# A gated delta rule stage that leaves its queries unnormalised and folds their squares into the output norm, on eight cores

## The chip, the cores and the metric

The program runs on all eight cores of one Trainium2 chip, two dies of four cores each. Every core runs the same instructions on its own part of the batch. The time is the device time of the slowest core, in microseconds (us). The engines of a core are TensorE (PE in the profile; its weight loads are PEld), VectorE (DVE), ScalarE (ACT), GpSimd (POOL) and SyncE (SP), which here only starts transfers. Each engine works through its own instructions in order and waits on semaphores where it needs another.

## What is computed

The reference is a chain of four blocks of a recurrent network. Only one part of the second block matters here, the gated delta rule, which runs beside the block's packed 4-bit MLP:

```python
def l2_norm(t):
    return t / jnp.sqrt(jnp.sum(t * t, axis=-1, keepdims=True) + EPS)      # EPS = 1e-6

def rms_norm(t, w):
    var = jnp.mean(t * t, axis=-1, keepdims=True)
    return t * jax.lax.rsqrt(var + EPS) * w

query, key = (l2_norm(query), l2_norm(key))        # 8 heads of 128, each serves two value heads
...
def step(Sm, inp):
    q_t, k_t, v_t, b_t, a_t = inp
    Sm = Sm * a_t[..., None, None]
    kv = jnp.einsum('bhk,bhkv->bhv', k_t, Sm)
    u = (v_t - kv) * b_t[..., None]
    Sm = Sm + k_t[..., None] * u[:, :, None, :]
    o = jnp.einsum('bhk,bhkv->bhv', q_t, Sm)
    return (Sm, o)
...
ctx = rms_norm(ctx, rms_w)                         # over the 128 values of a head
return gate * ctx @ w_out.T
```

An output `o` is linear in its query. If the query isn't divided by its norm n, the output is n times as large, and so is the root of its mean square; only the small constant EPS in the output norm has to be scaled with n squared. That is the identity on which the change stands.

## The kernel before

The stage handles the 16 value heads in four groups of four (`for gi in range(NG)`), in each engine's program the same loop. A group has two query heads and two key heads, four value heads, and 512 tokens in four chunks of 128 (`CH` = 4). `qkv` holds the group's projections by feature: tiles 0 and 1 are keys, 2 and 3 queries, 4 to 7 values.

In a group, PE projects (`project`), ACT copies the result out of PSUM with the first tap of the convolution (`tap`), DVE adds the three other taps (`conv`, L1590), ACT applies SiLU (`silu`). ACT squares the queries (`square`, L1231), PE sums the squares over the features with a matmul of ones (`squares`, L960), ACT takes ln and exp of the sums, and DVE multiplies the queries by it (`norm`, L1820). Keys aren't multiplied; their norms go into small rates per token (`key_sums`, `key_norms`, `value_rates` at L1814).

Each chunk needs the inverse of a triangular 128x128 matrix for each head. `inverse(pair, middle, beside)` builds it for two chunks at once in seven doubling steps s = 0 to 6: PE transposes (L908, L920) and multiplies (L924, L934), DVE masks (L1639) and subtracts (L1653), ACT copies. `middle` and `beside` are the hooks into which the other work of the group is written by hand: into pair 0 the projections of the values and the matrices of chunks 2 and 3, into pair 1 the MLP and the recurrence over chunks 0 and 1 (`key_state` L1035, `query_state` L1045, `solve` L1055, `read_and_grow`). After it comes the recurrence over chunks 2 and 3, and with it `out_norm` (L1075: PE sums the squared outputs, from `osq`), `out`, and the first projections of the next group. So the order around the change is one written out by hand for each engine; nothing schedules it.

POOL has a list of its own in each group: it cuts matrices to their triangle (`lower` L1450, `upper` L1456), copies the columns that PE multiplies by (`first_columns` L1479, `dr_Lc`), multiplies the queries by their decay (`decayed_queries` L1465) and unpacks six units of the next group's MLP weights (`finish_unit` L226 to L236, four f32 operations of 128x512 each and a cast; `take_unit` L205 and L206 on DVE and `unpack_unit` L215 to L217 on ACT feed it). In the first group it first waits for the tensor `dr_crow` and finishes two units of that group, and two more behind `decayed_queries`.

`build_a` (DVE) makes a chunk's query matrix and ends with L1625, which raises the decay `G` of the chunk to a floor; POOL's `decayed_queries` waits for that (`g`). The state is set to zero by DVE at the start of a group (L1583).

## Time and profile before

| | us |
|---|---|
| median of three runs (888.0 to 889.77) | 888.43 |
| the profiled execution | 888.8 |
| its span on its slowest core (core 6) | 887.1 |
| spans of the other cores | 882.0 to 885.9 |
| delta rule and MLP stage, in that span | about 149 to 640 |

All cores show a granted TensorE clock of 0.951 to 0.957 of full speed, and the two dies are alike. Over the span PE is busy 88%, DVE 73%, ACT 54%, POOL 32%. The four groups of the stage start to start take some 140, 115.3, 115.3 and 120 us (the first includes the start of the stage, the last its end). In the timeline rows further down an instruction group is shown with its start, its busy time, and in brackets how long its engine had been idle and who released it. Matmuls overlap, so the busy time of a PE row is a little longer than from its start to the next row's start.

### The profile page before, as it was taken

Reading aid. Unit: us, or ns where it says so; the run is one execution under the profiler, and the core shown is the slowest. Engines: PE = TensorE matmul, PEld = TensorE weight load, DVE = VectorE, ACT = ScalarE, POOL = GpSimd, SP = SyncE. Lnnn points to the kernel's source line nnn. Section 1 sums busy time; section 2 is a strip of 40 time slices with the busy share of each in tenths; the row PEclk is TensorE's granted clock in tenths of the full one; section 3 lists DMA queues with packets and bytes.
Section 4 is the critical chain, followed back from the end, with each engine's and each line's share of the span. In section 5 each row is a group of like instructions: output and inputs, shape, how many; then the busy total and the mean of one; then the engine's idle time right before and its main releaser. Section 6 shows DMA issues by size and latency. Waiting matters only on the chain. (4 is left out here: it accounts for less than half of the span.)

```text
span 887.1 us, 12452 instructions; the slowest of 8 cores (882.0 to 887.1 us)
## 1 busy us (share of the span) xinstructions
PE 777.6 (88%) x4067; PEld 587.8 (66%) x4067; DVE 643.5 (73%) x1449; ACT 478.8 (54%) x964; POOL 283.1 (32%) x354
## 2 busy tenths in 40 slices
PE   3779976379899998999989999899698999899998
PEld 1334434256797767977669876698466887667777
DVE  5999987778777986779876698755535666568862
ACT  3766623866458664587645686533333343445551
POOL 0164420547757463555545545400110000000000
PEclk9989996789999999999999999999898999799999
DMA  6100004000100103001020030000199200300000
GB/s 164 61 1 0 1 0 126 25 0 25 72 25 1 48 1 97 25 1 48 1 96 24 1 105 1 0 2 1 29 378 296 110 1 1 107 1 0 1 2 12
DMA packets 17439, 41.99 MB, mean 47 GB/s; under 512 B 7392, under 2 KB 8960, under 8 KB 15328
## 3 DMA queue, kind: packets, MB, share of 16 engines
q1 hardware_dynamic: 15712, 30.86, 11.7%
q0 software_dynamic: 1664, 10.34, 3.3%
q8 instruction: 33, 0.54, 0.2%
q14 instruction: 30, 0.25, 0.1%
HBM read 36.67 MB, written 0.26 MB: 42 GB/s over the span
## 5 line engine op out<-in xcount | busy, mean ns | idle before, releaser
L1590 DVE SCALAR_TENSOR_TENSOR dr_qkv<-bank,dr_cw,dr_qkv 128x511 f32<-128x511 f32 (+2 forms) x96 | 71.2, 746 | 2.0
L1298 ACT ACTIVATE dr_X<-bank 128x256 f32<-128x256 f32 x96 | 35.9, 385 | 52.3 <-PE bank L920 52.1
L934 PEld LDWEIGHTS bank<-dr_W,dr_X 128*128 128x128 f32 x384 | 49.2, 191 | 22.0 <-DVE dr_W L1639 16.4
L865 PE MATMUL bank<-xn_fm,dr_wq 128*128 128x512 f32 x128 | 62.9, 616 | 0.0
L515 POOL TENSOR_TENSOR ma_dbx<-ma_u,ma_b_row 128x512 f32<-128x512 f32 x32 | 43.1, 1352 | 53.2 <-DVE ma_h L617 34.7
L934 PE MATMUL bank<-dr_W,dr_X 128*128 128x128 f32 x384 | 52.0, 278 | 7.9 <-DVE dr_W L1639 7.9
L1479 POOL COPY dr_Lc<-dr_L 128x256 f32<-128x256 f32 x96 | 53.6, 608 | 0.0
L1985 PE MATMUL bank<-e_part,e_w 128*128 128x512 f32 (+1 forms) x200 | 52.7, 407 | 0.4 <-DVE shared L2178 0.4
L334 PE MATMUL bank<-ma_hc,ident 128*128 128x512 f32 x64 | 36.3, 653 | 12.0 <-DVE ma_hc L582 12.0
L617 DVE TENSOR_TENSOR_SCAN ma_h<-ma_da,ma_dbx 128x512 f32<-128x512 f32 x32 | 45.6, 1424 | 1.5 <-POOL ma_dbx L515 0.4
L1653 DVE TENSOR_TENSOR dr_Yb<-dr_Ya,bank 128x256 f32<-128x256 f32 x48 | 20.3, 422 | 32.2 <-PE bank L934 31.7
L1985 PEld LDWEIGHTS bank<-e_part,e_w 128*128 128x128 f32 (+1 forms) x200 | 36.8, 192 | 8.9 <-DVE shared L2178 1.3
L2073 ACT ACTIVATE e_hp<-shared 128x512 fp32r<-128x512 f32 (+1 forms) x25 | 15.8, 633 | 47.6 <-DVE shared L2178 47.6
L1639 DVE TENSOR_TENSOR dr_W<-bank,dr_same 128x256 f32<-128x256 f32 x96 | 37.4, 417 | 4.2 <-PE bank L924 3.1
L2432 POOL MEMSET mla_wv<- 128x512 f32 x1 | 0.5, 526 | 112.0 <-POOLq L49 112.0
L865 PEld LDWEIGHTS bank<-xn_fm,dr_wq 128*128 128x128 f32 x128 | 23.5, 199 | 17.5 <-issue 17.1
L2175 DVE TENSOR_TENSOR shared<-shared,bank 128x512 f32<-128x512 f32 (+1 forms) x25 | 17.2, 688 | 24.4 <-PE bank L1985 23.2
L972 PE MATMUL bank<-xn_fm,nv_wgt 128*128 128x256 f32 x128 | 34.3, 393 | 0.0
L972 PE MATMUL bank<-xn_fm,nv_wup 128*128 128x256 f32 x128 | 34.2, 391 | 0.0
L1450 POOL TENSOR_SCALAR_AFFINE_SELECT dr_L<-dr_L 128x512 f32<-128x512 f32 x16 | 10.6, 663 | 73.7 <-DVE dr_L L1608 73.7
L2011 PE MATMUL bank<-e_w,e_hp 128*128 128x256 f32 (+1 forms) x200 | 32.0, 304 | 1.0 <-DVE e_hp L2127 1.0
L1085 PE MATMUL bank<-dr_wo,dr_o 128*128 128x256 f32 x128 | 30.7, 383 | 2.3 <-DVE dr_o L1748 1.2
(404 smaller groups left out, 2218.1 us busy)
## 6 DMA issues: line engine op xcount, KB each, us to landing
e_w<-in_e_w POOLq DMA_DIRECT2D x4, 1328.0 KB, 18.8
dr_wq<-in_dr_wq SPq DMA_DIRECT2D x4, 1024.0 KB, 5.7
e_w<-in_e_w POOLq DMA_DIRECT2D x1, 2560.0 KB, 27.1
e_w<-in_e_w SPq DMA_DIRECT2D x1, 2048.0 KB, 13.8
dr_wg<-in_dr_wg SPq DMA_DIRECT2D x4, 512.0 KB, 6.6
dr_wo<-in_dr_wo SPq DMA_DIRECT2D x4, 512.0 KB, 4.3
mla_wo<-in_mla_wo SPq DMA_DIRECT2D x1, 2048.0 KB, 11.6
mla_wqn<-in_mla_wqn SPq DMA_DIRECT2D x1, 1536.0 KB, 7.2
```

The costliest lines, as they stand in the source:

```text
L334: pe.matmul(y_ps[k][:], ident[:], hc[:, i % 4, :], start=(n == 0), stop=(n == NS - 1)).then_inc(sig["y_used"], 1)
L515: pool.tensor_tensor(dbx[:, i % 4, :], u[:, k, :], b_row[:, n % 3, :], ALU.mult).then_inc(sig["dbx"], 1)
L617: dve.tensor_tensor_scan(h[:, i % 2, :], da[:, i % DA, :], dbx[:, i % 4, :], 0.0, ALU.mult, ALU.add).then_inc(sig["h"], 1)
L865: last = pe.matmul(ps[TILE[i]][:], wq[:, k, i * P:(i + 1) * P], xn_fm[:, k, :], start=(k == 0), stop=(k == K2 - 1))
L934: last = pe.matmul(ps[WB[j]][:, HW + q * P:HW + (q + 1) * P], X[:, j, q, :], W[:, j, of_pair(q)], start=True, stop=True)
L972: last = pe.matmul(ps[MLP][:, n * HS:(n + 1) * HS], w_[:, gi % 2, k, f * P:(f + 1) * P], xn_fm[:, k, z_ * HS:(z_ + 1) * HS], start=(k == 0 ...
L1298: act.activation(X[:, j].rearrange("p q n -> p (q n)"), ps[XB[j]][:, 0:HW], ACT.Copy).then_inc(sig["xt"], 1)
L1479: pool.tensor_copy(Lc[:, j, s - 1, :].rearrange("p (h n b) -> p h n b", h=HG, n=1 << s), L[:, c].rearrange("p h (b two n) -> p h two n b", ...
L1590: ins = dve.scalar_tensor_tensor(out=qkv[:, i, n:], in0=ps[TILE[i]][:, 0:S - n], scalar=cw[:, i, 3 - n:4 - n], in1=qkv[:, i, n:], op0=ALU. ...
L1639: dve.tensor_tensor(blocks(W[:, j]), blocks(ps[WB[j]][:, 0:HW]), bc(same[s - 1][:], 2, 1 << s), ALU.mult).then_inc(sig["w"], 1)
L1985: last = pe.matmul(ps[2 * (u % 2) + n][0:rows(u), :], l, r, start=(i == 0), stop=(i == len(terms) - 1))
L2011: last = pe.matmul(half_bank(4, t), part_, w2[0:rows(u), u, :], start=(u == 0 and t % 2 == 0 and n == 0), stop=(u == NU - 1 and n == 1), s ...
```

## The change

Queries stay as SiLU leaves them. `square`, `squares`, the two ln and two exp over whole tiles, and `norm` go. In their place, once the decayed queries are made and all products with the raw queries are done, ACT squares both query tiles in place, scaled by a constant (`query_squares`, one operation of 128x1024, after the second gelu of pair 1, for all groups). For each chunk POOL adds them to the squared outputs in `osq` (`with_query`, one operation of 128x512), and PE's `out_norm` waits for that sum (`osum`) instead of for `osq`. Before, `sq` and `osq` were one tensor.

The rest is moves. DVE's four floors L1625 go from the ends of `build_a` to the middle of step 5 of pair 0 (`floors`). `value_rates` goes from the middle of step 6 to beside step 1. POOL sets the state to zero, before `lower(0)`. `key_state(0)` waits only for the first three value chunks, and `query_state(0)` for the fourth. In the first group `conv(2)` and `conv(3)` come before `rows_of_sums`, which makes `dr_crow`; ACT applies SiLU between the taps and to the queries ahead of the keys' copies, `first_halves` comes first of all; PE computes the two key Gram matrices ahead of the decay rows.

```diff
                     def query_state(c):
                         pe.wait_ge(sig["qg"], at("qg", c + 1))
-                        if c >= 1:
+                        if c == 0:
+                            pe.wait_ge(sig["vt"], at("vt", CH))
+                        else:
                             pe.wait_ge(sig["o1"], at("o1", c))
...
                     def out_norm(c):
-                        pe.wait_ge(sig["osq"], at("osq", c + 1))
+                        pe.wait_ge(sig["osum"], at("osum", c + 1))
                         pe.matmul(ps[OSS[c]][:], ones[:], osq[:, c % 2, :], start=True, stop=True).then_inc(sig["oss"], 1)
...
-                    gram(0, False).then_inc(sig["kk_ps"], 1)
-                    squares(2)
-                    pe.wait_ge(sig["kt"], at("kt", 1))
-                    gram(1, False).then_inc(sig["kk_ps"], 1)
-                    squares(3)
...
+                    def query_squares():
+                        act.wait_ge(sig["qg"], at("qg", CH))
+                        act.wait_ge(sig["kk_ps"], at("kk_ps", CH))
+                        both = qkv[:, KG:QK, :].rearrange("p k n -> p (k n)")
+                        act.activation(both, both, ACT.Square, scale=P * EPS ** 0.5).then_inc(sig["qq"], 1)
...
-                    for i in range(KG, QK):
-                        act.wait_ge(sig["ss"], at("ss", i - KG + 1))
-                        st.mark(act.activation(ps[TILE[i]][:], ps[TILE[i]][:], ACT.Ln, bias=eps[:, 0:1]))
-                    st.wait()
-                    for i in range(KG, QK):
-                        act.activation(ps[TILE[i]][:], ps[TILE[i]][:], ACT.Exp, scale=-0.5, bias=qb[:, 0:1]).then_inc(sig["rn"], 1)
...
+                    def with_query(c):
+                        pool.wait_ge(sig["osq"], at("osq", c + 1))
+                        pool.wait_ge(sig["qq"], at("qq", 1))
+                        four = osq[:, c % 2, :].rearrange("p (k two n) -> p k two n", k=KG, two=2)
+                        pool.tensor_tensor(four, four, bc(qkv[:, KG:QK, c * P:(c + 1) * P], 2, 2), ALU.add).then_inc(sig["osum"], 1)
+                    if gi:
+                        pool.wait_ge(sig["qs"], at("qs", 0))
+                        pool.wait_ge(sig["s"], at("s", 0))
+                    pool.memset(state[:], 0.0).then_inc(sig["s"], 1)
...
-                    if gi + 1 < NG:
-                        for u in range(NU):
+                    for u in range(NU):
+                        if gi + 1 < NG:
                             finish_unit(pool, packed, gi + 1, u)
+                        if u in (1, 2, 3, 4):
+                            with_query(u - 1)
...
                         conv(0)
                         conv(1)
+                        conv(2)
+                        conv(3)
                         rows_of_sums()
                         decay_of_start()
-                        conv(2)
-                        conv(3)
```

POOL's list in a group that has a next one, where the weight units are finished. `nv_wup` and `nv_wdn` are weights, `shared` the unpacked parts. Before:

```order
63 L236 TENSOR_TENSOR nv_wup<-nv_wup,shared 128x512
64 L226 CAST nv_wdn<-nv_m 128x512
65 L229 TENSOR_TENSOR nv_wdn<-nv_wdn,shared 128x512
66 L231 TENSOR_TENSOR nv_wdn<-nv_wdn,shared 128x512
67 L232 TENSOR_TENSOR shared<-shared 128x512
68 L236 TENSOR_TENSOR nv_wdn<-nv_wdn,shared 128x512
69 L226 CAST nv_wdn<-nv_m 128x512
```

and after:

```order
66 L236 TENSOR_TENSOR nv_wup<-nv_wup,shared 128x512
67 L1476 TENSOR_TENSOR dr_osq<-dr_osq,dr_qkv 128x512
68 L226 CAST nv_wdn<-nv_m 128x512
69 L229 TENSOR_TENSOR nv_wdn<-nv_wdn,shared 128x512
70 L231 TENSOR_TENSOR nv_wdn<-nv_wdn,shared 128x512
71 L232 TENSOR_TENSOR shared<-shared 128x512
72 L236 TENSOR_TENSOR nv_wdn<-nv_wdn,shared 128x512
73 L1476 TENSOR_TENSOR dr_osq<-dr_osq,dr_qkv 128x512
74 L226 CAST nv_wdn<-nv_m 128x512
```

The sum for chunk 2 stands behind unit 3 (of 0 to 5), that for chunk 3 behind unit 4.

DVE in steps 5 and 6 of pair 0, a steady group. `dr_W` is masked by L1639 (L1642 after), `dr_Yb<-dr_Ya` and `dr_Y<-dr_Yb` are the subtractions, L1590 the convolutions. Before:

```order
403 L1639 TENSOR_TENSOR dr_W<-bank,dr_same 128x256 x2
404 L1653 TENSOR_TENSOR dr_Yb<-dr_Ya,bank 128x8x32 x2
...
408 L1639 TENSOR_TENSOR dr_W<-bank,dr_same 128x256 x2
409 L1814 TENSOR_TENSOR dr_be_all<-dr_be_all,dr_kr 128x16
410 L1590 SCALAR_TENSOR_TENSOR dr_qkv<-bank,dr_cw,dr_qkv 128x511
411 L1590 SCALAR_TENSOR_TENSOR dr_qkv<-bank,dr_cw,dr_qkv 128x510
412 L1653 TENSOR_TENSOR dr_Y<-dr_Yb,bank 128x4x64 x2
```

and after:

```order
393 L1642 TENSOR_TENSOR dr_W<-bank,dr_same 128x256 x2
394 L1628 TENSOR_SCALAR dr_G<-dr_G 128x512 x4
395 L1656 TENSOR_TENSOR dr_Yb<-dr_Ya,bank 128x8x32 x2
...
399 L1642 TENSOR_TENSOR dr_W<-bank,dr_same 128x256 x2
400 L1590 SCALAR_TENSOR_TENSOR dr_qkv<-bank,dr_cw,dr_qkv 128x511
401 L1590 SCALAR_TENSOR_TENSOR dr_qkv<-bank,dr_cw,dr_qkv 128x510
402 L1656 TENSOR_TENSOR dr_Y<-dr_Yb,bank 128x4x64 x2
```

The four floors now stand between the masks and the subtractions of step 5, and the small product with `dr_be_all` has left step 6 (it is beside step 1).

## Rows read from the trace of the kernel before

**Rows 1.** Waits of TensorE (PE) in 150 to 640 us: engine, written tensor, line <- who released it: us in total, times, longest us

```profile
PE bank L960 <- ACT dr_sq L1231: 8.6, 1, 8.6
PE bank L908 <- DVE dr_Y L1653: 8.1, 4, 2.5
PE bank L934 <- DVE dr_W L1639: 7.9, 8, 2.3
...
PE bank L1085 <- DVE s_mix L1758: 0.8, 2, 0.4
```

**Rows 2.** Timeline of PE, third group: start us, busy us, engine, line, operation, count, [idle us before <-releaser]

```profile
422.29 1.16 PE L934 MATMUL bank<-dr_W,dr_X 128*128 128x128 f32 x8 [1.00 <-DVE dr_W L1639]
...
451.39 1.06 PE L908 MATMUL bank<-ident,dr_L 128*128 128x128 f32 x8 [2.42 <-DVE dr_Y L1653]
...
463.10 1.10 PE L1035 MATMUL bank<-dr_state,dr_qkv 128*128 128x256 f32 x4 [1.54 <-DVE dr_vtok L1703]
...
464.04 1.05 PE L1045 MATMUL bank<-dr_G,dr_state 128*128 128x128 f32 x8
```

**Rows 3.** Timeline of VectorE (DVE), third group

```profile
408.05 0.48 DVE L1583 MEMSET dr_state<- 128x512 f32 x1
...
419.33 0.65 DVE L1625 TENSOR_SCALAR dr_G<-dr_G 128x512 f32<-128x512 f32 x1
...
446.73 2.48 DVE L1814 TENSOR_TENSOR dr_be_all<-dr_be_all,dr_kr 128x16 f32<-128x16 f32 x1
```

**Rows 4.** Timeline of PE and GpSimd (POOL), start of the third group

```profile
412.51 0.63 POOL L1450 TENSOR_SCALAR_AFFINE_SELECT dr_L<-dr_L 128x512 f32<-128x512 f32 x1 [9.61 <-DVE dr_L L1608]
...
413.30 0.60 PE L908 MATMUL bank<-ident,dr_L 128*128 128x128 f32 x4
```

**Rows 5.** Busy time by window: window, length, busy of PE, PEld, DVE, ACT, POOL, granted PE clock, DMA share, GB/s

```profile
451.39:463.10 11.71, 10.17 (x60) 9.05 (x61) 7.90 (x18) 5.85 (x11) 0.86 (x2) 0.85 0.33 127
566.75:576.78 10.03, 8.49 (x60) 7.87 (x61) 7.22 (x16) 4.12 (x8) 0.00 (x0) 1.00 0.00 0
```

**Rows 6.** Timeline of POOL, DVE and PE, start of the first group

```profile
161.20 0.63 POOL L226 CAST nv_wup<-nv_m 128x512 f32<-128x512 int32 x1 [40.48 <-DVE dr_crow L1561]
...
161.94 4.54 DVE L1590 SCALAR_TENSOR_TENSOR dr_qkv<-bank,dr_cw,dr_qkv 128x511 f32<-128x511 f32 x6
...
171.82 1.26 POOL L236 TENSOR_TENSOR nv_wup<-nv_wup,shared 128x512 f32<-128x512 f32 x1
...
179.31 0.74 PE L908 MATMUL bank<-ident,dr_L 128*128 128x128 f32 x4
```

**Rows 7.** Timeline of POOL, DVE and PE, middle of the first group

```profile
207.04 3.36 POOL L1465 TENSOR_TENSOR dr_G<-dr_G,dr_qkv 128x128 f32<-128x128 f32 x8
...
210.88 0.91 DVE L1639 TENSOR_TENSOR dr_W<-bank,dr_same 128x256 f32<-128x256 f32 x2
...
225.81 4.49 POOL L1479 COPY dr_Lc<-dr_L 128x256 f32<-128x256 f32 x7
...
226.48 0.71 PE L924 MATMUL bank<-dr_Ya,dr_Lc 128*128 128x128 f32 x4 [1.76 <-POOL dr_Lc L1479]
```

**Rows 8.** Timeline of DVE, POOL and PE, end of the second group

```profile
371.89 1.49 DVE L206 TENSOR_SCALAR nv_sg<-nv_code 128x512 int32<-128x512 int32 x1
...
387.36 1.27 POOL L236 TENSOR_TENSOR nv_wup<-nv_wup,shared 128x512 f32<-128x512 f32 x1
...
388.83 0.42 DVE L206 TENSOR_SCALAR nv_sg<-nv_code 128x512 int32<-128x512 int32 x1
...
395.46 1.28 POOL L236 TENSOR_TENSOR nv_wdn<-nv_wdn,shared 128x512 f32<-128x512 f32 x1
...
396.29 1.02 PE L1075 MATMUL bank<-dr_sq,ones 128*128 128x512 f32 x2
```

**Rows 9.** Timeline of ACT and PE, end of the fourth group

```profile
626.59 0.60 ACT L1314 ACTIVATE dr_sq<-bank 128x512 f32<-128x512 f32 x1 [1.73 <-PE bank L1068]
...
628.12 1.02 PE L1075 MATMUL bank<-dr_sq,ones 128*128 128x512 f32 x2
```

More of the change, by code:

```diff
@@ L1129, in _ @@
                     k_tok(1)
-                    if gi == 0:
+                    if gi:
+                        mlp_down(gi - 1, 1)
+                    gram(0, False).then_inc(sig["kk_ps"], 1)
+                    pe.wait_ge(sig["kt"], at("kt", 1))
+                    gram(1, False).then_inc(sig["kk_ps"], 1)
+                    if gi:
+                        mlp_down(gi - 1, 2)
+                    else:
                         pe.wait_ge(pre["crow"], 1)
@@ L1391, in beside_second @@
                         gelu(s)
+                        if s == 1:
+                            query_squares()
                         if s == 2:
@@ L1582, in _ @@
                     be = be_all[:, gi, :]
-                    dve.memset(state[:], 0.0).then_inc(sig["s"], 1)
                     def conv(i, at=at, taps=(1, 2, 3)):
@@ L1680, in beside_first @@
                             build_l(2)
+                            value_rates()
                         elif s == 2:
@@ L1695, in middle_first @@
                     def middle_first(s):
-                        if s == 6:
-                            value_rates()
+                        if s == 5:
+                            for c in range(CH):
+                                floors(c)
+                        elif s == 6:
                             conv(7, taps=(1, 2))
```

77 lines of the change are left out of this document (28 added, 49 removed).

## The prediction

> **What bounds the kernel now.** I read the busy shares first: PE is busy 88% of the span, more than any other engine. In a steady group PE never rests long, so the group is as long as PE's own work and the few waits in it. The list of PE's waits over the stage [rows 1] names them: one of 8.6 us for the squared queries (first group only), four of about 2.4 us for `dr_Y`, eight for `dr_W` of 7.9 us together. The timeline of a steady group [rows 2] shows where they stand: 1.00 us in step 1, 2.42 us before the second pair, 1.54 us at `key_state(0)`. Group 2 repeats group 1 within 0.02 us, so one group stands for three. Only these waits, and PE work that is removed, can shorten the stage; a new wait of PE counts in full.
>
> **Steady groups, term by term.**
> The two `squares` products cost PE some 0.9 us each, as the one of the same shape in `out_norm` does (busy 1.02, the pipe's end included [rows 8]), together 1.7. But what PE does next is the transpose L908 of `dr_L`, and POOL has only just cut that matrix: its select ends at 412.51 + 0.63 = 413.14, L908 starts at 413.30 [rows 4]. Without the squares PE stands there earlier and waits. `dr_L` itself comes earlier only by DVE's memset, which leaves the queue just ahead of the key sums: 0.48 us busy, 0.4 to the next start [rows 3]. So this term is 0.4, not 1.7.
> Step 1 (1.00 us wait for `dr_W`): two floors leave DVE ahead of it, 0.65 us the one [rows 3]. Together they cover the wait: 1.0.
> Step 1 gets `value_rates` instead, 128x16, which delays `dr_W` of step 2. In step 6 it took 2.48 us [rows 3], because POOL was copying all the while. At its new place POOL is idle, so I take 0.1 to 0.3; there is slack of that size. The floors of chunks 2 and 3 leave about as much. Net nothing.
> Step 5: four floors fill a slot of 1.7 us in which DVE waited for PE. They take 0.65 at most [rows 3]; with POOL idle I take 0.4, as L206, of the same size, does [rows 8]. Nothing.
> Step 6: without the 2.48 us DVE is done with two taps before PE's product arrives, and the 2.42 us wait falls to about 0.2: 2.25.
> This wait also cost clock. From L908 to L1035 took 11.71 us in group 2 at a granted clock of 0.85 on average and 10.03 us in group 3 at 1.00 [rows 5], with the same work. So 1.7 us more each in groups 1 and 2, where the clock stood at its lower level (1.2 GHz) for some us behind the wait.
> `key_state(0)` no longer waits for the fourth value chunk, but `query_state(0)` behind it does. `key_state` moves under the wait; it lasts 464.04 - 463.10 = 0.94 [rows 2]. That is the gain, and not 1.54: 0.95 in each of four groups.
> `query_squares` is one ACT operation of about 1.1 us (twice one of 512 columns, 0.60 [rows 9]) beside a wait of ACT; nothing.
> Sum: 3 x (0.4 + 1.0 + 2.25) + 2 x 1.7 + 4 x 0.95 = 18.2 us gained.
>
> **First group.** Here POOL decides. It starts its two units when `dr_crow` is there, at 161.20, and ends them at 171.82 + 1.26 = 173.08 [rows 6]. Now six taps stand before `dr_crow`, 4.54 us [rows 6]: POOL starts at 165.7, ends at 177.6, sets the state (0.5, what it takes DVE [rows 3]), and has the first `dr_L` cut (0.63 [rows 4]) at 178.8. PE's L908 was at 179.31 [rows 6]. The 8.6 us wait for the squares becomes a wait of about 12 for POOL, and L908 moves by less than 0.5. PE comes out of it at the lower clock, which gives that back.
> In the steps behind it the floors leave DVE and PE waits of 1.8 and 2.3 shrink [rows 1]. I put step 5 at 3 us earlier than before; 2 if the clock falls in step 2 as before, 4 if it doesn't.
> But then the moved floors bite. `decayed_queries` started at 207.04. Now it waits for two floors in step 5, behind the mask L1639 at 210.88 [rows 7]: 210.88 + 0.7 + 0.8 = 212.4, 5.3 later. Behind it in POOL's list stand two units and the copies `dr_Lc`, and for those PE already waited: copies at 225.81, PE at 226.48 after 1.76 us of idling [rows 7]. POOL has no gap between 207 and 226, so all 5.3 go through: 226.48 - 3 + 5.3 = 228.8. PE arrives there some 8 us early, so it loses clock too, 1.7 by the price above. Net loss 2.3 + 1.7 = 4.0 us (3 to 5).
>
> **End of a group.** The sums for chunks 2 and 3 stand behind units 3 and 4 on POOL, and PE's `out_norm` waits for them, with `out`, a projection and the next group's start queued behind.
> Chunk 3: unit 4 ends at 395.46 + 1.28 = 396.74, but PE's L1075 ran at 396.29 [rows 8]. The sum takes 1.27 like POOL's other f32 operation of that size [rows 8], so `out_norm(3)` can't start before 398.1: 1.8 later. A wait of 0.4 for `s_mix` further on [rows 1] swallows part. This is the lower bound, 1.3.
> Chunk 2: the sum runs from 388.63, the end of unit 3, to 389.9, as PE wants it; nothing by itself. But in the same 1.3 us DVE unpacks (L206 at 388.83, 0.42 with POOL idle). With POOL busy the same operation took 1.49 at 371.89 [rows 8]. So it ends 1.1 later, unit 4 is fed 1.1 later, and `out_norm(3)` starts 3.0 later; 2.5 are left after the swallowed wait.
> The Trainium skill (SBUF — State Buffer, "Who interferes with whom") says that DVE in a two-port mode and GpSimd hold a common port pair for a whole instruction and the other fully blocks. By that rule the sum for chunk 2 costs DVE its whole length, and the term is 2.5 and not 1.3; rows 8 show the same, 1.49 against 0.42.
> I take 2.5 for groups 0 to 2. The new wait of PE is 2.5 us long, as long as those that cost clock in two of three groups; I take one loss of 1.7 in the three (between 0 and 5.1).
> In the last group POOL has no units. The sum for chunk 3 starts when `osq` is done, 626.59 + 0.60, and ends at 628.5; PE was at 628.12 [rows 9]: 0.6 lost.
> Sum: 7.5 + 1.7 + 0.6 = 9.8 us lost.
>
> **Total.** -18.2 + 4.0 + 9.8 = -4.4. From the profiled execution, 888.8, that is 884.4; the median lies 0.4 below that execution, so 884.0.
>
> **Rivals.**
> A. The sum for chunk 2 doesn't hold DVE up, because it comes before or after L206. Then the end of a group costs 1.3, and such a wait leaves the clock alone: -18.2 + 4.0 + 4.5 = -9.7, 878.7. For it: the two are 0.2 us apart. Against it: POOL's sum is ready at the very end of unit 3.
> B. Units 3 and 4 end earlier with everything else, and the sums are hidden; only the first group costs: -14.2, 874.2. Against it: unit 4 starts on ACT's part, which follows the recurrence, not POOL's own past.
> C. Slower. `with_query(3)` behind unit 4 costs more than everything gained. The gain outside the group ends is 14.2; less the 0.6 of the last group, three ends must cost 4.5 each from where it decides. That is 2.5, 1.7 of clock in every group, and 0.3 more, which one more blocked DVE operation (1.1) gives: 5.3 each, 888.4 - 14.2 + 0.6 + 15.9 = 890.7. For it: DVE has four unpacking operations beside POOL's units there. Against it: it needs the clock to fall three times of three.
> D. The change doesn't do what it says: a wait stays because another engine ends it. For step 6 that would be PE's own product, 0.65 behind its start; I left 0.2 us for it. Part of the range.
>
> **How the numbers follow.** The forecast has 0.52, A 0.22, B 0.07, C 0.19. The forecast's own bounds are 880 and 888, from clock losses 0 to 3, and 3 to 5 in the first group. The range goes from 875.5 (A with the first group at its lower bound and a gain of 1 or 2 in step 2) to 890.5 (just short of C's full price); B and the far half of C are left out. A measurement of this kernel tells 0.2%, 1.8 us, from no change. Same, 886.6 to 890.2, takes 0.08 of the forecast and 0.06 of C. Faster: 0.44 + 0.22 + 0.07 = 0.73; same 0.14; slower 0.13.
>
> **What would show it.** Right if, in the changed profile, PE waits for POOL's `dr_osq` at `out_norm(3)` in groups 0 to 2 by 2 to 3 us; if the wait before the second pair is under 0.5 us and the granted clock behind it 1.00; if PE waits more than a microsecond for POOL at L908 at a steady group's start; if in the first group PE waits 7 to 9 us for `dr_Lc`; if `key_state(0)` starts without a wait and `query_state(0)` has one of about 0.6. The steady group would then be 111 to 113 us instead of 115.3. It is wrong if POOL is idle when `osq` of chunk 3 is done, or if `dr_Lc` in the first group isn't late; both would make the kernel faster than I say. It would be wrong on the other side if L206 and its like stretch in several places in each group end.

## The result, and the profile after it

The changed kernel takes 901.08 us (median of 4 runs, 898.20 to 901.41), the kernel before 888.21 beside it (4 runs): ratio 1.0135, 95% interval 1.011 to 1.0159. It is slower by 1.3%, outside the range of the prediction. The profiled execution took 901.31 us with a span of 899.6. All ratios below are to the kernel before, timed beside each kernel; "us of ratio" means the ratio's difference times 888.2.

These are TensorE's (PE's) waits in the changed kernel from 150 to 660 us, to be laid beside [rows 1]. The lines have moved a little: L911 was L908, L923 was L920, L927 was L924, L937 was L934, L1650 was L1647.

```profile
PE bank L911 <- POOL dr_L L1438: 15.4, 4, 12.5
PE bank L927 <- POOL dr_Lc L1467: 8.4, 1, 8.4
PE bank L1075 <- POOL dr_osq L1476: 6.9, 4, 2.2
...
PE bank L923 <- DVE dr_Ya L1650: 6.0, 3, 2.1
PE bank L937 <- DVE dr_W L1642: 3.8, 4, 2.9
...
PE bank L1045 <- DVE dr_vtok L1709: 2.7, 4, 0.7
...
PE bank L911 <- DVE dr_Y L1656: 1.2, 4, 0.6
```

The list has what the prediction asked for: L1075 waits 2.2 us for `dr_osq`, L927 8.4 us for `dr_Lc`, the four waits for `dr_Y` shrank from 8.1 us to 1.2, and `query_state` has its 0.67. But it has one row that the prediction hasn't: L923 waits 2 us for VectorE's (DVE's) `dr_Ya` in three groups. The timeline of PE shows where; the third group answers to [rows 2], the others to [rows 6 to 8].

```profile
177.50 1.97 PE L911 MATMUL bank<-ident,dr_L 128*128 128x128 f32 x8 [12.48 <-POOL dr_L L1438]
...
230.96 1.22 PE L927 MATMUL bank<-dr_Ya,dr_Lc 128*128 128x128 f32 x4 [8.36 <-POOL dr_Lc L1467]
...
239.71 1.13 PE L1045 MATMUL bank<-dr_G,dr_state 128*128 128x128 f32 x8 [0.67 <-DVE dr_vtok L1709]
...
407.01 1.76 PE L1075 MATMUL bank<-dr_osq,ones 128*128 128x512 f32 x2 [2.19 <-POOL dr_osq L1476]
...
424.62 0.66 PE L911 MATMUL bank<-ident,dr_L 128*128 128x128 f32 x4 [0.96 <-POOL dr_L L1438]
...
459.37 0.85 PE L911 MATMUL bank<-ident,dr_L 128*128 128x128 f32 x6 [0.57 <-DVE dr_Y L1656]
...
465.25 0.44 PE L923 MATMUL bank<-ident,dr_Ya 128*128 128x128 f32 x2 [1.78 <-DVE dr_Ya L1650]
```

And this is what VectorE and GpSimd (POOL) did ahead of the wait at 465.25, and what the change had moved there:

```profile
396.75 1.49 DVE L206 TENSOR_SCALAR nv_sg<-nv_code 128x512 int32<-128x512 int32 x1
405.70 1.27 POOL L1476 TENSOR_TENSOR dr_osq<-dr_osq,dr_qkv 128x512 f32<-128x512 f32 x1
435.48 0.17 DVE L1820 TENSOR_TENSOR dr_be_all<-dr_be_all,dr_kr 128x16 f32<-128x16 f32 x1
450.91 1.68 DVE L1628 TENSOR_SCALAR dr_G<-dr_G 128x512 f32<-128x512 f32 x4
451.75 6.96 POOL L1453 TENSOR_TENSOR dr_G<-dr_G,dr_qkv 128x128 f32<-128x128 f32 x16 [5.60 <-ACT dr_qkv L1224]
458.66 1.82 POOL L1467 COPY dr_Lc<-dr_L 128x256 f32<-128x256 f32 x3
459.83 4.97 POOL L1467 COPY dr_Lc<-dr_L 128x256 f32<-128x256 f32 x10
460.81 4.91 DVE L1650 TENSOR_TENSOR dr_Ya<-ident,dr_W 128x256 f32<-128x256 f32 x2
```

The four floors fit into step 5 as forecast, 1.68 us together. But `decayed_queries` (L1453) starts behind the first two of them, at 451.75 (its row names ScalarE as the releaser; with the floors back it starts at 438.39, as shown below), and the twelve copies of `dr_L`'s columns follow it at 458.66. They run until 464.8. L1650, with which the second pair begins and both of whose inputs are in SBUF, ends only at 465.7; one of the two took 4.38 us:

```profile
L1650 DVE TENSOR_TENSOR dr_Ya<-ident,dr_W x4: 602/869/4381, 427.8 to 465.1; 128x256 f32<-128x256 f32 x4
```

(count, and ns of one: least, median, most.) Before the change the copies ran from 443.03 to 449.19, and `value_rates` beside them lasted from 446.73 to 449.21 [rows 3]:

```profile
443.03 6.16 POOL L1479 COPY dr_Lc<-dr_L 128x256 f32<-128x256 f32 x12
```

Last, the windows of PE (window, length, busy of PE, granted clock, DMA share, GB/s). The first is the end of a group, L1075 to the next L911; the others run from L923's start to L1045 in three groups.

```profile
407.01:424.62 17.61, 16.65 (x66) 0.90 0.19 60
465.25:471.59 6.34, 5.67 (x36) 1.00 0.06 20
348.85:356.64 7.79, 7.12 (x36) 0.78 0.02 5
580.74:588.54 7.80, 7.13 (x36) 0.78 0.00 0
```

The same stretch takes 1.45 us longer in the two groups where the clock fell. At the group's end 17.61 us stand against 17.01 before, where PE had the two `squares` products more and a clock of 1.00.

### The profile page after: what moved, and what is told of

Its sections match the earlier page's. It is cut to its first block and busy times, and to the rows that moved or that the text cites. A ratio compares the mean times of both kernels' runs of the same rounds, so it can differ in the third digit from the quotient of the medians.

```text
span 899.6 us, 12422 instructions; the slowest of 8 cores (891.0 to 899.6 us)
## 1 busy us (share of the span) xinstructions
PE 781.5 (87%) x4051; PEld 591.8 (66%) x4051; DVE 649.3 (72%) x1437; ACT 466.4 (52%) x942; POOL 304.1 (34%) x374
## 5 line engine op out<-in xcount | busy, mean ns | idle before, releaser
L1590 DVE SCALAR_TENSOR_TENSOR dr_qkv<-bank,dr_cw,dr_qkv 128x511 f32<-128x511 f32 (+2 forms) x96 | 71.0, 745 | 1.9
L937 PEld LDWEIGHTS bank<-dr_W,dr_X 128*128 128x128 f32 x384 | 50.0, 194 | 17.4 <-DVE dr_W L1642 10.3
L937 PE MATMUL bank<-dr_W,dr_X 128*128 128x128 f32 x384 | 52.7, 281 | 3.8 <-DVE dr_W L1642 3.8
L1467 POOL COPY dr_Lc<-dr_L 128x256 f32<-128x256 f32 x96 | 51.5, 593 | 0.0
L1642 DVE TENSOR_TENSOR dr_W<-bank,dr_same 128x256 f32<-128x256 f32 x96 | 37.4, 416 | 11.9 <-PE bank L927 11.1
L1476 POOL TENSOR_TENSOR dr_osq<-dr_osq,dr_qkv 128x512 f32<-128x512 f32 x16 | 20.8, 1302 | 58.7 <-ACT dr_osq L1314 58.7
L927 PE MATMUL bank<-dr_Ya,dr_Lc 128*128 128x128 f32 x192 | 32.4, 296 | 8.4 <-POOL dr_Lc L1467 8.4
L2430 POOL MEMSET mla_wv<- 128x512 f32 x1 | 0.5, 524 | 110.6 <-POOLq L49 110.6
L1453 POOL TENSOR_TENSOR dr_G<-dr_G,dr_qkv 128x128 f32<-128x128 f32 x64 | 27.9, 469 | 22.4 <-ACT dr_qkv L1224 22.4
L1085 PE MATMUL bank<-dr_wo,dr_o 128*128 128x256 f32 x128 | 34.3, 416 | 1.2 <-DVE dr_o L1754 1.2
## 6 DMA issues: line engine op xcount, KB each, us to landing
e_w<-in_e_w SPq DMA_DIRECT2D x1, 2048.0 KB, 13.1
```

Of the source, the lines that this page charges most:

```text
L937: last = pe.matmul(ps[WB[j]][:, HW + q * P:HW + (q + 1) * P], X[:, j, q, :], W[:, j, of_pair(q)], start=True, stop=True)
L1085: last = pe.matmul(out_cols, o[:, c % 2, h, :], wo[:, h, :], start=(h == 0), stop=(h == HG - 1))
L1467: pool.tensor_copy(Lc[:, j, s - 1, :].rearrange("p (h n b) -> p h n b", h=HG, n=1 << s), L[:, c].rearrange("p h (b two n) -> p h two n b", ...
L1590: ins = dve.scalar_tensor_tensor(out=qkv[:, i, n:], in0=ps[TILE[i]][:, 0:S - n], scalar=cw[:, i, 3 - n:4 - n], in1=qkv[:, i, n:], op0=ALU. ...
L1642: dve.tensor_tensor(blocks(W[:, j]), blocks(ps[WB[j]][:, 0:HW]), bc(same[s - 1][:], 2, 1 << s), ALU.mult).then_inc(sig["w"], 1)
```

## The experiments

The theories. Theory 1: the floors' place costs twice, by GpSimd's lateness in the first group and by the copies' meeting with L1650 in the others. Theory 2: the group ends cost, as chunk 3's sum stands behind unit 4. Theory 3: the order of the first group. Theory 4, on what holds L1650, stands with its run, and so do the rivals.

The runs form four sets, each on a chip of its own with the kernel before beside it: `floors_back`, `sum3_early`, `first_back`, `before_vr`; then `floors_first`, `floors_sum3`, `combo_234`, `before_vr_ks`; then `tiny_sums`, `copies_first`, `combo_in`, `squares_back`; and the last three. The kernel before took some 889 us in three of them, but 893.2 in the second, and the changed kernel wasn't timed in any. Differences between ratios are therefore differences between chips as well, and a few us of them prove little.

### Each part undone alone

**Floors back** (for all groups, and for the first group alone, there with `if gi == 0`):

```diff
@@ build_a(c), DVE
                         last.then_inc(sig["a0"], 1)
+                        floors(c)
@@ middle_first(s)
-                        if s == 5:
-                            for c in range(CH):
-                                floors(c)
```

> The changed kernel with one part undone: each chunk's floor stands again at the end of its build_a on VectorE, as before the change; nothing else differs. Theory 1 (late queries): the four floors in step 5 delay GpSimd's decayed_queries and everything behind it by about 5 us. In the first group that makes the 8.4 us wait of TensorE for dr_Lc; in the steady groups it puts GpSimd's copies beside VectorE's L1650 (4.9 us for two instead of 1.1 to 1.7), and TensorE waits 2.1, 1.8 and 2.1 us at L923 and loses clock there. With the floors back the wait at L927 in the first group is under 3 us, the waits at L923 are under 0.3, the wait in step 1 comes back at about 1.0 in each steady group, and the time is 8 to 14 us below the changed kernel: 887 to 893. Rival (the group ends alone make the loss, by the sums for chunks 2 and 3): the wait at L927 moves into others, time 898 to 902. Rival (the floors' own work is what counts): the same work is done, no change.

> The changed kernel with the floors back at the end of build_a in the first group alone; groups 1 to 3 keep them in step 5. It splits the 12 us that putting all floors back gave. Theory: two separate costs. The first group's part (wait for dr_Lc at L927 of 8.4 us and the clock behind it) goes: about 5 us by L1045 of group 0. The steady part stays: waits of 2.1, 1.8 and 2.1 us at L923 for dr_Ya. Time 5 to 7 us below the changed kernel, 894 to 897. Rival (the steady part is small and the first group makes nearly all of it): 889 to 891. Rival (the first group's loss is made up later, since PE's waits further on absorb it): 900 to 901.

Measured: all floors back 0.9951 (0.9912 to 0.9990), 16 us of ratio below the changed kernel; first group alone 1.0035 (1.0021 to 1.0048), 9 us. So each share is about half, some 9 us in the first group and 7 in the steady ones; the intervals don't say which is larger. The waits of the first run, from PE's list:

```profile
PE bank L937 <- DVE dr_W L1639: 8.0, 8, 2.9
PE bank L1075 <- POOL dr_osq L1476: 6.9, 4, 2.2
...
PE bank L927 <- POOL dr_Lc L1467: 2.6, 1, 2.6
```

L923 is gone from it, and the waits in step 1 are back within the 8.0 (1.13 to 1.16 us each). `decayed_queries` starts 13.1 us ahead of the second pair (438.39 against 451.52) instead of 7.6, and L1650 (there L1647) takes 1.14 us for two where the changed kernel has 4.91:

```profile
438.39 1.70 POOL L1453 TENSOR_TENSOR dr_G<-dr_G,dr_qkv 128x128 f32<-128x128 f32 x4
...
452.96 1.14 DVE L1647 TENSOR_TENSOR dr_Ya<-ident,dr_W 128x256 f32<-128x256 f32 x2
```

In the first group L911 to L1045 takes 52.8 us with that group's floors back against 62.2 in the changed kernel, while L923 keeps its 6.0 us in the three other groups:

```profile
180.13 1.97 PE L911 MATMUL bank<-ident,dr_L 128*128 128x128 f32 x8 [12.48 <-POOL dr_L L1438]
...
226.83 0.71 PE L927 MATMUL bank<-dr_Ya,dr_Lc 128*128 128x128 f32 x4 [2.62 <-POOL dr_Lc L1467]
...
232.93 1.13 PE L1045 MATMUL bank<-dr_G,dr_state 128*128 128x128 f32 x8 [0.67 <-DVE dr_vtok L1711]
```

Theory 1 holds in both parts. The times came out inside the expectations (888.64 in 887 to 893, 896.4 in 894 to 897); by the ratios its price is higher than their middles of 11 and 6 us.

**Chunk 3's sum ahead of unit 4:**

```diff
@@ POOL, units of the next group
-                        if u in (1, 2, 3, 4):
+                        if u in (1, 2, 3):
                             with_query(u - 1)
+                        if u == 3:
+                            with_query(3)
```

> The changed kernel with one part moved: GpSimd adds chunk 3's query squares directly behind chunk 2's, ahead of unit 4 of the next group and not behind it. Theory 2 (group ends): TensorE's wait of 2.2 us for dr_osq at L1075 in three groups comes from unit 4 standing ahead of the sum, and the clock that falls behind it costs as much again. Then the wait is 0.6 us or less, the granted clock at 407 to 415 and at 523 to 532 us is above 0.9, and the time falls by 5 to 9 us: 892 to 896. Rival (the wait only moves: unit 4 ends 1.3 us later, and what TensorE needs from it in the next group, conv and projection, is as late): a new wait for unit 4's work, time 899 to 902. If the floors alone (theory 1) explain the loss, no more than 2 us here.

Measured: 1.0025 (0.9985 to 1.0065), 10 us of ratio. The wait is 0.57 us in place of 2.19, and the window from L1075 to L911 is 1.69 us shorter than in the changed kernel because its clock stays up:

```profile
400.33 1.12 PE L1075 MATMUL bank<-dr_osq,ones 128*128 128x512 f32 x2 [0.57 <-POOL dr_osq L1476]
```
```profile
400.33:416.26 15.93, 14.96 (x67) 1.00 0.20 66
```

(1.6 + 1.7) x 3 = 9.9 us, which is the gain. Unit 4 ends later and PE has no new wait for it.

**No work in the sums** (the kernel leaves the queries' squares out of the output norm but for four columns):

```diff
@@ with_query(c), POOL
-                        pool.tensor_tensor(four, four, bc(qkv[:, KG:QK, c * P:(c + 1) * P], 2, 2), ALU.add)...
+                        few = osq[:, c % 2, 0:4]
+                        pool.tensor_tensor(few, few, qkv[:, KG, c * P:c * P + 4], ALU.add)...
```

> The changed kernel with the sums' work taken out: at each of the four places GpSimd adds 4 columns where it added 512, so that order and signals stay and the 1.3 us of work each go. The queries' squares are left out of the norm but for those columns. It prices the sums as a whole: putting chunk 3's ahead of unit 4 took 1.1% off the ratio to the kernel before (1.0135 to 1.0025). Theory 2 as the prediction had it (the sum for chunk 2 also holds up VectorE's unpacking and so unit 4, by about 1.1 us, and the sum itself lies in TensorE's path): L1075 waits 0.3 or less and three group ends are 1 to 2 us shorter than with the early sum: ratio 0.997 to 1.000. Rival 1 (place is all, the work is hidden): ratio 1.001 to 1.004, as with the early sum. Rival 2 (unit 4 itself is late, whatever the sums): L1075 still waits 1 us or more and the ratio stays over 1.006.

Measured: 0.9996 (0.9972 to 1.0019), where the expectation from theory 2 was 0.997 to 1.000, but L1075 waits 0.51 us and not 0.3 or less. That is about the wait with the early sum (0.57). L206 ahead of unit 4 takes 0.42 us again:

```profile
395.15 0.42 DVE L206 TENSOR_SCALAR nv_sg<-nv_code 128x512 int32<-128x512 int32 x1
```
```profile
PE bank L1075 <- POOL dr_osq L1476: 1.5, 3, 0.5
```

The order is that of the changed kernel here, and the long wait is gone all the same. So it takes both, the place behind unit 4 and the work of the sums; with either gone 0.5 to 0.6 us are left. Whether the sums' work costs another 2.6 us in the early place (the difference of the ratios) isn't settled: the two intervals overlap, and from L1045 to L1075 the traces differ by 0.26 to 0.29 us a group. Both are still about 1 us behind the kernel before there (48.75 and 48.48 against 47.56 us), so the step over GpSimd costs something even without its work.

**The first group's order back** (DVE: `rows_of_sums` and `decay_of_start` ahead of `conv(2)`; PE: `decay_rows` behind `k_tok(1)`; ACT: `first_halves` and `silu(2)`, `silu(3)` behind the decays):

```diff
@@ DVE, first group
                         conv(0)
                         conv(1)
-                        conv(2)
-                        conv(3)
                         rows_of_sums()
                         decay_of_start()
+                        conv(2)
+                        conv(3)
```

> The changed kernel with the order of the first group as before the change: VectorE does the row sums and the start of the decays ahead of conv 2 and 3, TensorE takes decay_rows behind k_tok, ScalarE has its old order of taps, silu and first halves. Theory 3 (first group): GpSimd starts its two units 4.5 us earlier, and the wait of 12.5 us for dr_L at L911 is gone or under 6 us; but the wait behind it, for dr_Lc at L927, is as long or longer since that one is set by the floors (theory 1). Time within 3 us of the changed kernel: 898 to 903, with dr_Lc's copies ending no earlier than 228. Rival (the order of the first group is the cause of the loss there): L927 starts 4 us earlier and the time falls to 895 or 897.

Measured: 1.0066 (1.0022 to 1.011), 6 us of ratio. L911 waits 7.06 us for GpSimd in place of 12.48, and starts at 174.64:

```profile
174.64 1.11 PE L911 MATMUL bank<-ident,dr_L 128*128 128x128 f32 x4 [7.06 <-POOL dr_L L1440]
...
227.74 1.22 PE L927 MATMUL bank<-dr_Ya,dr_Lc 128*128 128x128 f32 x4 [8.35 <-POOL dr_Lc L1469]
```

L927 still waits 8.35 us, but all stand some 3 us earlier: the wait for the copies counts from GpSimd's start and not from PE's. The rival was right: the new order was a cost of its own. Its size is less sure, as the two intervals touch.

### One part of the change alone, in the kernel before

```diff
@@ beside_first(s), DVE (and taken out of middle_first(6))
                         elif s == 1:
                             build_l(2)
+                            value_rates()
@@ second kernel besides: key_state(c), query_state(c), PE
                         if c == 0:
-                            pe.wait_ge(sig["vt"], at("vt", CH))
+                            pe.wait_ge(sig["vt"], at("vt", CH - 1))
...
+                        if c == 0:
+                            pe.wait_ge(sig["vt"], at("vt", CH))
```

> The kernel before with one part of the change alone: value_rates stands in step 1 of the first pair and not in step 6. The prediction's term for it: the 2.42 us wait ahead of the second pair goes (three groups, 2.25 us each) and the clock behind it stays at 1.0 in groups 1 and 2 (1.7 us each): together 10 us, 878 to 880. Rival (the gain is taken back within the group: the second pair then starts earlier, while GpSimd's copies still run, and VectorE's two-input operation L1647 at its start stretches as it does in the changed kernel): 883 to 888, with a wait of 1 us or more at L920 in the steady groups. In the first group little changes in either case.

> The kernel before with two parts of the change alone: value_rates in step 1, and key_state(0) waiting for three of four value chunks, query_state(0) for the fourth. The first alone gave 6.1 us (884 against 890 in the same runs). The prediction's term for the second: 0.95 us in each of four groups, the length of key_state, as the wait of 1.54 us at L1035 becomes one of 0.67 at L1045: 879 to 881. Rival (the gain is lost at once, since the residue behind key_state waits for VectorE's fourth chunk anyway): 883 to 884.

Measured: `value_rates` alone 0.9908 (0.9871 to 0.9946), 8.2 us faster than before, where 10.1 was the term; a group takes 111.5 us instead of 115.3. With `key_state` 0.9892 (0.9867 to 0.9917): 1.4 us more by the ratios, where the term was 3.8, and the intervals leave room for both. Its trace has the wait of 0.67 us in place of 1.54. But the two kernels ran on different chips. In this one's trace the three group ends take 17.75, 17.56 and 17.91 us at a clock of 0.91 to 0.93, where `before_vr` has 17.02 at 1.00, and no wait stands ahead of them:

```profile
391.51:409.07 17.56, 17.56 (x72) 0.93 0.20 60
```

That hides some 2 us of what `key_state` gives. The rival, in which L1647 meets the copies, didn't come: the floors stand early there, and so do the copies.

### The costs taken away together

> The changed kernel with two repairs at once: floors back at the end of build_a, and chunk 3's query squares added ahead of unit 4. Alone they gave 12.4 and 8.2 us. If they are independent: 901.1 - 20.6 = 880.5, within 879 to 883, with L1075's wait at 0.6, L927's under 3 and L923's under 0.3. Rival (both repair one and the same thing, clock above all, and overlap): 885 to 889.

Measured: 0.9895 (0.9878 to 0.9913), 21 us of ratio below the changed kernel, where the two alone gave 16 and 10. The expectation had 879 to 883 if they add up and 885 to 889 if they overlap; 883.85 is between, and the intervals leave room for either. By one trace of each kernel the missing 5 us are clock. With the floors back two of the three group ends already kept it in spite of the 2.2 us wait (15.92 us at 1.00), and with both repairs all three ends ran at 0.89 to 0.90, behind waits of 0.6:

```profile
393.41:409.94 16.53, 16.53 (x66) 0.89 0.18 64
```

So the three ends take 49.4 us in either kernel, and only the shorter waits are won. How much of that is the chip isn't known: this is the second set again.

The next has in addition the first group's order, and its floors here:

```diff
@@ middle_first(s), DVE
-                        if s == 5:
-                            for c in range(CH):
-                                floors(c)
-                        elif s == 6:
+                        for c in {2: (0, 1), 3: (2,), 4: (3,)}.get(s, ()):
+                            floors(c)
+                        if s == 6:
```

> The changed kernel with three repairs: chunk 3's query squares ahead of unit 4, the first group's order as before the change, and the floors neither at the end of build_a nor all in step 5, but two in the gap of step 2, one in step 3 and one in step 4 of the first pair, where VectorE waits for TensorE, each no later than GpSimd is ready for decayed_queries. If the steps of the prediction that came true (step 1, value_rates, key_state) add up without the three costs, it beats both kernels: 881 from the two repairs, less 2 to 4 of the first group's order, less 1 to 3 of the wait in step 1 that stays away: 873 to 878. Rival (the floors in the gaps of steps 2 to 4 delay VectorE while GpSimd cuts A and L, and stretch: waits at L937 of 1 us and more, or a new one at L911): 880 to 886.

> The combination with three repairs, but the floors at their old place at the end of build_a; against the one that has them in the gaps of steps 2 to 4 (ratio 0.9802). It prices the prediction's term for step 1: with floors ahead of it, TensorE waits for dr_W in steps 1 and 2. By the prediction 1.0 us in each of three steady groups: ratio 0.983 to 0.985. By the trace of the version with the floors back and the early sum, where that wait is 0.53, 0.52 and 0.37: ratio 0.981 to 0.983. Rival (the gaps cost as much as they give): 0.979 to 0.981.

Measured: 0.9802 (0.9779 to 0.9824) with the floors in the gaps, and 0.9831 (0.9768 to 0.9894) with them in `build_a`. By its ratio the first is 2.0% faster than the kernel before and 3.3% faster than the changed one. Its steady groups take 110.6 to 111.0 us. PE's wait in step 1, 1.13 to 1.16 us in the second, isn't there in the first, which is the prediction's 1.0; the ratios can't tell the two apart.

**The squares put back** into the first of these:

```diff
@@ PE, behind gram(0) and, with tile 3, behind gram(1)
+                    pe.wait_ge(sig["silu"], at("silu", KG + 1))
+                    pe.matmul(ps[TILE[2]][:], ones[:], qkv[:, 2, :], start=True, stop=True)
```

> The best combination (ratio 0.9802) with two products put back on TensorE behind gram(0) and gram(1) in each group, of the shape that the removed squares had (ones by 128x512, of the queries themselves, result not used). It prices what the removal of the squares is worth. The prediction's term was 0.4 us a group and not 1.7 to 1.8, because TensorE would wait for dr_L instead: then the ratio is 0.981 to 0.982. Rival (with the other repairs nothing waits at L911 in a steady group, so the full length of two products counts in all four groups, or in three, since the first group waits 7 us there): ratio 0.985 to 0.989.

Measured: 0.9816 (0.9764 to 0.9868). That is the expectation, but the interval is too wide to exclude the rival at 0.985. The traces say more. The windows from L1075 to L911, of `combo_in`, of `combo_234` and of this one:

```profile
390.39:406.31 15.92, 14.96 (x66) 1.00 0.21 66
```
```profile
388.50:405.39 16.89, 16.89 (x66) 0.87 0.19 63
```
```profile
391.84:408.35 16.51, 16.51 (x70) 1.00 0.20 64
```

`combo_in` and `squares_back` ran on the same chip: at a clock of 1.00 the two products cost 0.6 us a group, where the prediction had 0.4. In `combo_234`, without them, the clock was lower at this place and the window longer, behind a wait of 0.58 us as in the two others. Missing products alone don't lower it: `combo_in` has none and stayed at 1.00, and `combo_copies` below, the same kernel but for the place of the copies, has none either and keeps 1.00 on a third chip:

```profile
392.06:407.99 15.93, 14.97 (x67) 1.00 0.19 66
```

A clock of 0.87 to 0.93 at a group's end behind a wait of under 0.6 us stands in three traces, those of `floors_sum3`, `combo_234` and `before_vr_ks`, and all are of the second set, in which the kernel before was slower too. So it may be a trait of that chip; that isn't shown, as no kernel was traced on two chips.

### What holds L1650

**Copies ahead of `decayed_queries`** on GpSimd, in the changed kernel (and, as the last run, in the best combination):

```diff
+                    first_columns(1)
                     decayed_queries((0, 1))
                     decayed_queries((2, 3))
                     if gi == 0:
                         for u in range(NEXT, NU):
                             finish_unit(pool, packed, 0, u)
-                    first_columns(1)
```

> The changed kernel, floors in step 5 as in it, but on GpSimd the copies dr_Lc for the second pair stand ahead of decayed_queries (and of the first group's remaining units). If theory 1 is right in both its parts, this undoes the first and not the second: in the first group the copies no longer wait for the floors, L927's wait of 8.4 us is gone or under 3; in the steady groups decayed_queries, 16 products that read SBUF, now run where the copies ran, beside VectorE's L1650 at the second pair's start, and L923 still waits about 2 us if any GpSimd work holds it up. Time near that of the floors put back in the first group alone: ratio 1.002 to 1.007. Rival (it was the copies that held VectorE, not GpSimd's work as such): L923's waits gone, ratio 0.994 to 0.998. Rival (late decayed queries are needed at L1045): a wait for dr_G there, ratio over 1.01.

Measured: 0.9959 (0.9935 to 0.9983), 16 us of ratio, as much as with all floors back. That is the rival: L923's waits are gone too, though sixteen products run beside L1650:

```profile
449.61 5.96 POOL L1453 TENSOR_TENSOR dr_G<-dr_G,dr_qkv 128x128 f32<-128x128 f32 x13
```
```profile
452.49 1.56 DVE L1650 TENSOR_TENSOR dr_Ya<-ident,dr_W 128x256 f32<-128x256 f32 x2
```

They stretch it from 1.14 to 1.56 us and no more. It also shows that late queries hurt nobody but the copies behind them: L1045 has no wait for `dr_G`. In the first group L927's wait gave way to 5.78 us at L937, because DVE's `take_unit` stands in its queue, waiting for the unit that GpSimd now finishes later.

**The copies as products, and the copies halved:**

```diff
@@ first_columns, POOL
-                                pool.tensor_copy(to, piece)
+                                pool.tensor_tensor(to, piece, bc(ones[:, 0:HC]..., 1, HG), ALU.mult)
@@ the other kernel
+                                pool.tensor_copy(to[:, 0:2], piece[:, 0:2])
+                                pool.tensor_copy(to[:, 2:4], piece[:, 2:4])
```

> The changed kernel with GpSimd's copies dr_Lc written as products with a tile of ones (tensor_tensor, two inputs in SBUF), same place, same data. Each should take longer than a copy's 0.39 us, about as decayed_queries' products do per column (0.42 for 128 columns, so 0.6 to 0.8 for 256). Theory 4 (the copy as an operation holds VectorE's two-input reads; a two-input product does not): L1650 takes 1.4 to 2.5 us for two instead of 4.9, and L923 waits 0.5 us or less in the steady groups. But the copies take 8 to 9 us and not 5, so the first group's wait at L927 grows by 1 to 3. Ratio 1.005 to 1.012. Rival (any GpSimd string of back-to-back reads holds it; copies_first escaped by luck of timing): L1650 7 us or more, L923 waits 4 us, ratio 1.02 or more.

> The changed kernel with each of GpSimd's copies dr_Lc split in two of half the columns: 24 instructions at a pair where there were 12. If VectorE is held up for one GpSimd instruction at a time and gets its turn at the next boundary, L1650 falls to 2 us or less for two and the waits at L923 go. If the string of back-to-back copies holds it as a whole, L1650 stays at 4.5 us or more, longer by as much as the string is, and L923 waits 2 us or more. I lean to the second, since with 0.39 us copies one L1650 took 4.4 us, some ten copies long. Ratio 1.012 to 1.02 then.

> The best combination (ratio 0.9802) with the copies ahead of decayed_queries on GpSimd. With the floors early, decayed_queries starts early too and the copies end before L1650, so nothing is to be had from the steady groups; in the first group L927's wait of 2.7 us goes and, as in the run with this order alone, a wait for dr_W at L937 may take its place. Expected ratio 0.978 to 0.982, no difference by the waits but up to 2 us in the first group. Rival (the order was all that mattered and frees more): 0.975 or less.

Measured: as products 1.037 (1.0313 to 1.0426); halved 1.0138 (1.0075 to 1.0201). From each trace the work on `dr_Lc` and L1650 (L1651):

```profile
L1468 POOL TENSOR_TENSOR dr_Lc<-dr_L,ones x96: 712/842/1118, 181.1 to 601.4; 128x256 f32<-128x256 f32 x96
...
472.10 8.13 DVE L1650 TENSOR_TENSOR dr_Ya<-ident,dr_W 128x256 f32<-128x256 f32 x2
```
```profile
462.45 4.43 DVE L1651 TENSOR_TENSOR dr_Ya<-ident,dr_W 128x256 f32<-128x256 f32 x2
465.84 0.63 POOL L1469 COPY dr_Lc<-dr_L 128x128 f32<-128x128 f32 x1
```

Theory 4, that the copy as an operation holds L1650 and a product with two inputs wouldn't, falls. As products the copies hold L1650 for 8.1 us, so the operation isn't it. Halved, they hold the first of the two for 3.89 of the 4.43 us, across some eleven of them, so it isn't the length of an instruction either: DVE doesn't get its turn at the next boundary. Whole copies and products held it to the end of their string (464.8 and 479.3), the halved ones let it in before theirs. What tells these strings from the products of `decayed_queries`, which let it in, isn't found. Nor is it the copies as such, as the same ones at the first pair's start in the changed kernel let it in at once:

```profile
426.41 2.68 POOL L1467 COPY dr_Lc<-dr_L 128x256 f32<-128x256 f32 x4
```
```profile
427.83 1.66 DVE L1650 TENSOR_TENSOR dr_Ya<-ident,dr_W 128x256 f32<-128x256 f32 x2
```

The combination with the copies first: 0.9821 (0.9778 to 0.9863), no different from 0.9802. With early floors no gain from the order on GpSimd can be seen, as expected; the 5.8 us at L937 in the first group is there again.

## Why the prediction was wrong

It said 884.0 and a range of 875.5 to 890.5; 901.1 came. On the two profiled spans it forecast -4.4 us, and +12.5 was measured (899.6 against 887.1). The changed kernel's stage happened to reach L911 1.8 us earlier than the other reached L908 (177.50, 179.31), so the steps have to explain 4.4 + 12.5 + 1.8 = 18.7 us. A steady group took 116.9 and 115.0 us from L911 to L911, where 111 to 113 was forecast. Three rows that the table needs besides those shown, two of the kernel before and one of the changed kernel:

```profile
233.39 1.05 PE L1045 MATMUL bank<-dr_G,dr_state 128*128 128x128 f32 x8
348.73 1.05 PE L1045 MATMUL bank<-dr_G,dr_state 128*128 128x128 f32 x8
```
```profile
356.64 1.13 PE L1045 MATMUL bank<-dr_G,dr_state 128*128 128x128 f32 x8 [0.67 <-DVE dr_vtok L1709]
```

Point by point, from one trace of each kernel:

| step | forecast | measured | missing, us |
|---|---|---|---|
| step 1, three groups | wait of 1.0 gone | 0.3 left in two | 0.7 |
| second pair's start | 2.42 to 0.2 | 0.57 in one, 0.2 in the others | 0.4 |
| L1650 beside the copies | not in it | 2.1, 1.8, 2.1 at L923 | 6.0 |
| clock in that stretch | 1.7 won back in groups 1 and 2 | won in group 2, not in 1, 1.45 lost in 3 | 3.2 |
| `key_state(0)` | 0.95 each | 1.54 became 0.67: 0.87 | 0.2 |
| start of group, squares | 0.4 | 1.1 (17.01 to 15.93 at clock 1.00) | -2.1 |
| `out_norm(3)` | 3.0 later, 2.5 left | 2.8 later | 0.9 |
| clock behind it | falls once in three | falls three times, 1.69 each | 3.4 |
| last group | 0.6 | 0.55 | 0 |
| first group to L1045 | 3.05 lost | 8.13 lost (54.08 to 62.21) | 5.1 |

The column sums to 17.8; 0.9 us have no place in it.

**The step that failed outright** is the one on the floors in step 5, "Nothing". It was right for VectorE, the engine on which they stand. But they free `decayed_queries`, and behind that in GpSimd's list are the copies. The prediction saw this delay in the first group and followed it only there. In the steady groups PE doesn't wait for the copies; but against the second pair's start they came 7.6 us later (443.03 against 451.39 before, 458.66 against 459.37 now; the pair itself had moved up), onto the one operation on which the whole pair waits. That cost 6.0 us of waits and 3.2 of clock by the table. The same text had read that copies held `value_rates` for 2.48 us [rows 3], and never asked what they would meet at their new time. Putting the floors back removed L923's waits, and so did moving the copies alone.

**The first group** was right in its mechanism, too small in size. `decayed_queries` moved by 5.8 us against L911 (forecast 5.3), and all of it went through. The "3 us earlier" in front of it didn't come: PE reached L927 45.1 us after L911, and 45.4 before the change. The wait in step 2 came out at 2.94 us, longer than the 2.3 before. Behind the 8.36 us wait PE lost some 2.6 us of clock and not 1.7 (230.96 to 239.71 is 8.75 us; the same work took 6.10 in the run with the first group's floors back). And the new order of the first group, which I took as neutral because `squares` had waited there anyhow, gave away some 4 us that removing them could have won (`first_back`; nine traces with the new order have L911 at 176.2 to 180.6, four with the old and no squares at 173.5 to 176.9). These start times hold what came before the stage too; GpSimd's idle time ahead of its first unit, 40.48 us before and 41.65 in `first_back` against 44.84 in the changed kernel, shows some 3 us of it.

**The group ends** were right: unit 4's L206 took 1.49 us beside the sum, not 0.42 [rows 8], and L1075 came 2.8 us late. With 4 columns in the sum it takes 0.42 (`tiny_sums`). The Trainium skill (SBUF — State Buffer, "Who interferes with whom") has DVE in a two-port mode and GpSimd block each other for a whole instruction; for L206 the trace agrees. The same section says that a DVE instruction with two SBUF inputs contends with a GpSimd instruction that reads SBUF; for L1650 the trace agrees (4.38 us for one beside the copies, 1.14 for two without), but here the hold lasted over a string of instructions, in `copies_half` over some eleven. What was undercounted at the group ends is the clock, three falls for one. How often it falls is partly chance: behind the same wait it fell in one end of three in `floors_back`. Rival C was the nearest, "the clock to fall in all three ends", but its price stopped at 890.7, because it too held the steady groups' gains safe.

**What was right**: the waits in steps 1 and 6, `value_rates`, `key_state`. `value_rates` shows by itself in `before_vr` (0.9908), the shorter wait of `key_state` in `before_vr_ks`, and all of them together once the three costs are gone (0.9802).

## What to carry to other kernels

When a step is moved to a later place, follow what it releases through the releasing engine's whole list, in every stage and not only where the receiver already waits; then look at what runs beside each of those operations at the new time. Put a sum for which TensorE waits ahead of work that nobody waits for yet: behind it the sum cost 3.3 us a group more than ahead of it. And split a mixed change before judging it: here the good parts were worth 2% and hidden under three bad placements.

## What the runs showed of the hardware

- A VectorE instruction with both inputs in SBUF can be held by GpSimd over many back-to-back instructions: one L1650 took 4.38 us beside copies of 0.39 to 0.65 us, and 3.89 beside halved ones of some 0.4. Beside another string, products of 128 columns, two of them took 1.56 us together. Which of the two happens wasn't settled.
- The operation's own size has nothing to do with such a hold: 128x16 took 2.48 us beside the copies [rows 3] and 0.17 with GpSimd idle.
- A wait of 2.2 us of TensorE doesn't always cost clock: behind it the window of a group's end ran at 0.90 in all three groups of the changed kernel, and at 0.90 once and 1.00 twice in `floors_back`. A fall there cost 1.69 us in 15.9, and one behind a wait of 2.13 us 1.45 in 6.3; behind the first group's 8.36 us it cost 2.65 in 6.1.
